# Spreading the dense layers of a batch quarter over more jobs of the next quarter

### Which function is being tuned?

```python
e = jnp.stack([tbl_0[ids[:, 0]], ..., tbl_39[ids[:, 39]]], axis=1)   # 2048 x 40 x 64
p = e[:, rowidx]                                                      # 780 pairs (row < col)
q = e[:, colidx]
z = jnp.einsum('bie,fie,bif->bi', p, param, q)                        # 2048 x 780
h = jnp.concatenate([z, dense_ctx], axis=1)                           # + 16 dense columns
h = jnp.maximum(h @ W_top1 + b_top1, 0.0)                             # 796 -> 512
h = jnp.maximum(h @ W_top2 + b_top2, 0.0)                             # 512 -> 256
y = h @ W_top3                                                        # 256 -> 1
```

### What does the change do?

The halves of the first layer move from jobs 13 to 34 to jobs 13 to 55 of the next quarter, the second layer from 44 and 49 to 60 and 65, the third from 56 to 70. So that `z` is still there when it is read, `z_t` gets eight slots, used in turn, in place of seven; the space comes from `y_row`, which now lies in a row of `h2`, and the wait for the store of `y` moves to the first writer of `h2`. The transposes of pairs 8 to 13 move by one or two jobs.

```diff
+Z_SLOTS = 8
...
-    if p < 10:
-        return t * JOBS + (-14, -10, -9, -5, 0, 3, 7, 11, 23, 24)[p]
+    if p < 14:
+        return t * JOBS + (-14, -10, -9, -5, 0, 3, 7, 11, 22, 23, 36, 44, 58, 63)[p]
     return t * JOBS + START[G] - 12 + 4 * h
...
 def h1_position(t, m, part):
-    return (t + 1) * JOBS + (13, 19, 25, 31)[m] + 3 * part
+    return (t + 1) * JOBS + (13, 25, 38, 50)[m] + 5 * part
...
 def h2_position(t, m):
-    return (t + 1) * JOBS + 44 + 5 * m
+    return (t + 1) * JOBS + 60 + 5 * m
...
 def y_position(t):
-    return (t + 1) * JOBS + 56
+    return (t + 1) * JOBS + 70
...
-        z_t = sb("z_t", [P, KT, QB])
+        z_t = sb("z_t", [P, Z_SLOTS, QB])
...
-        y_row = sb("y_row", [1, QB])
...
+        y_row = h2[0:1, 0, :]
...
+        def z_slot(t, z_block):
+            return (t * KT + z_block) % Z_SLOTS
...
             def relu_h2(t, m):
                 act.wait_ge(x_ready, x_number["h2", t, m] + 1)
+                if m == 0 and t > 0:
+
+                    act.wait_ge(y_stored, t * DMA)
...
             def copy_y(t):
                 act.wait_ge(x_ready, x_number["y", t, 0] + 1)
-                if t > 0:
-                    act.wait_ge(y_stored, t * DMA)
...
-                nc.scalar.activation(z_t[rows, z_block, :], z_ps[rows, :], ACT.Copy).then_inc(z_copied, 1)
+                nc.scalar.activation(z_t[rows, z_slot(t, z_block), :], z_ps[rows, :], ACT.Copy).then_inc(z_copied, 1)
...
-                    mm = nc.tensor.matmul(to, w1_sb[:, k, m * P:m * P + P], z_t[:, k, :],
+                    mm = nc.tensor.matmul(to, w1_sb[:, k, m * P:m * P + P], z_t[:, z_slot(t, k), :],
```

More of the change, by code:

```diff
@@ L384, in load_dense @@
             def load_dense(t):
-                act.dma_start(z_t[DENSE_ROW:P, LAST, :], dense_t[:, t * QB:t * QB + QB]).then_inc(dense_loaded, DMA)
+                act.dma_start(z_t[DENSE_ROW:P, z_slot(t, LAST), :], dense_t[:, t * QB:t * QB + QB]).then_inc(dense_loaded, DMA)
             def copy_pair(t, p):
@@ L405, in copy_y @@
                 act.wait_ge(x_ready, x_number["y", t, 0] + 1)
-                if t > 0:
-                    act.wait_ge(y_stored, t * DMA)
-                nc.scalar.activation(y_row[:], x_ps[0:1, :], ACT.Copy).then_inc(x_taken, 1)
+                nc.scalar.activation(y_row, x_ps[0:1, :], ACT.Copy).then_inc(x_taken, 1)
                 act.wait_ge(x_taken, x_number["y", t, 0] + 1)
-                act.dma_start(out[:, t * QB:t * QB + QB], y_row[:]).then_inc(y_stored, DMA)
+                act.dma_start(out[:, t * QB:t * QB + QB], y_row).then_inc(y_stored, DMA)
             def copy_z(t, b):
@@ L443, in _ @@
                                      ).then_inc(tail_taken, 1)
+            act.wait_ge(y_stored, (QUARTERS - 1) * DMA)
             for m in range(H2 // P):
@@ L448, in _ @@
             act.wait_ge(tail_ready, H1 // P + H2 // P + 1)
-            act.wait_ge(y_stored, (QUARTERS - 1) * DMA)
-            nc.scalar.activation(y_row[:], x_ps[0:1, :], ACT.Copy).then_inc(y_copied, 1)
+            nc.scalar.activation(y_row, x_ps[0:1, :], ACT.Copy).then_inc(y_copied, 1)
             act.wait_ge(y_copied, 1)
-            act.dma_start(out[:, (QUARTERS - 1) * QB:], y_row[:]).then_inc(y_stored, DMA)
+            act.dma_start(out[:, (QUARTERS - 1) * QB:], y_row).then_inc(y_stored, DMA)
             act.wait_ge(y_stored, QUARTERS * DMA)
```

### Where does the old version spend its time?

The page is one execution under the profiler, slowest core; times in us unless marked ns, Lnnn a source line. Parts: engine busy times, 40 slices in busy tenths (PEclk is TensorE's granted clock), DMA queues, the critical chain, the costliest instruction groups (busy, mean ns, idle before and its releaser), DMA issues.

```text
span 1279.4 us, 15067 instructions
## 1 busy us (share of the span) xinstructions
PE 1213.6 (95%) x6016; PEld 427.6 (33%) x6016; DVE 935.3 (73%) x840; ACT 84.5 (7%) x137; POOL 756.9 (59%) x767
## 2 busy tenths in 40 slices
PE   1379999999999999999999999999999999999999
PEld 0123333333333333333333333333333333333333
DVE  0248888989854688898864578988885568899970
ACT  0000000000100000000010000000011000000001
POOL 6777757577643567776763447777764355773310
PEclk9879999999999999999999999999999999999999
DMA  3244359998955789998995569999995477998840
GB/s 85 61 131 110 84 133 202 217 199 190 226 127 125 162 183 204 205 209 189 221 204 108 126 150 208 206 219 196 203 213 126 109 172 174 214 197 201 187 108 0
DMA packets 74684, 210.56 MB, mean 165 GB/s; under 512 B 20020, under 2 KB 20404, under 8 KB 60536
## 3 DMA queue, kind: packets, MB, share of 16 engines
q0 software_dynamic: 36176, 135.31, 54.7%
q1 hardware_dynamic: 38304, 74.15, 18.4%
q10 hardware_dynamic: 136, 0.14, 0.0%
HBM read 76.35 MB, written 0.01 MB: 60 GB/s over the span
## 4 chain that ended last, share of the span: by engine, by line
PE 85%; POOL 6%; DMA 4%; DVE 2%; issue 2%; DVEq 0%; ACT 0%; POOLq 0%
PE u L517 49%; PE z_ps L543 19%; PE x_ps L554 6%; POOL nat L358 6%; PE x_ps L496 3%; PE u L512 3%; DMA w_sb<-in_w_chunks 2%; DVE prod L473 2%; PE u L554 2%; PE x_ps L560 2%; DMA prod<-prod 1%; PE u L519 1%; PE u L611 1%; PE x_ps L566 0%; POOL prod L378 0%
## 5 line engine op out<-in xcount | busy, mean ns | idle before, releaser
L473 DVE TENSOR_TENSOR prod<-u,emb_t 128x1024 f32<-128x1024 f32 x720 | 835.2, 1218 | 227.9 <-PE u L519 225.3
L517 PE MATMUL u<-q_sb,w_sb 64*128 64x512 f32 x1520 | 735.1, 613 | 3.9 <-DMA w_sb<-in_w_chunks 2.9
L519 PE MATMUL u<-q_sb,w_sb 64*128 64x512 f32 x1520 | 735.5, 614 | 0.0
L358 POOL DMA_INDIRECT nat<-in_tbl,ids_sb x640 | 618.3, 966 | 197.1 <-issue 194.2
L517 PEld LDWEIGHTS u<-q_sb,w_sb 64*128 64x128 f32 x1520 | 262.1, 187 | 415.2 <-issue 248.5
L543 PE MATMUL z_ps<-prod,four 128*32 128x512 f32 x1952 | 272.3, 600 | 2.8 <-DVE prod L484 1.5
L519 PEld LDWEIGHTS u<-q_sb,w_sb 64*128 64x128 f32 x1520 | 262.1, 188 | 0.0
L374 POOL DMA_DIRECT2D prod<-prod x109 | 105.8, 971 | 252.4 <-DVE prod L473 233.8
L543 PEld LDWEIGHTS z_ps<-prod,four 128*32 128x32 f32 x1952 | 52.5, 108 | 171.7 <-issue 97.6
L496 PE MATMUL x_ps<-ident,nat 128*128 128x128 f32 x320 | 55.3, 298 | 56.8 <-DMA nat<-in_tbl,ids_sb 56.8
L394 ACT ACTIVATE q_sb<-x_ps 128x512 f32<-128x512 f32 x80 | 47.8, 598 | 648.6 <-PE x_ps L496 623.5
(11 more groups left out here) (24 smaller groups left out, 136.9 us busy)
## 6 DMA issues: line engine op xcount, KB each, us to landing
prod<-prod POOLq DMA_DIRECT2D x109, 1024.0 KB, 8.4
w_sb<-in_w_chunks SPq DMA_DIRECT2D x160, 320.0 KB
emb_t<-q_sb SPq DMA_DIRECT2D x288, 64.0 KB
nat<-in_tbl,ids_sb POOLq DMA_INDIRECT x640
w_sb<-in_w SPq DMA_DIRECT2D x1, 1792.0 KB, 7.9
w_sb<-in_w SPq DMA_DIRECT2D x1, 512.0 KB, 8.4
ids_sb<-in_ids SPq DMA_DIRECT2D x1, 240.0 KB, 4.4
z_t<-in_dense_t ACTq DMA_DIRECT2D x4, 32.0 KB, 2.0
```

The source lines that it names most:

```text
L358: nc.gpsimd.indirect_dma_start(out=nat[:, g % NAT_SLOTS, b, f, :], out_offset=None, in_=tables[2 * p + f], in_offset=bass.IndirectOffsetOn ...
L473: nc.vector.tensor_tensor(prod[:, slot, :, :], u[:, j % U_SLOTS, :, :], emb_t[:, g, half:half + 1, :].to_broadcast([P, 2, QB]), ALU.mult). ...
L517: nc.tensor.matmul(u[:, j % U_SLOTS, 0, :], w[0:E, :], q_sb[0:E, q_slot(t, p), :], start=True, stop=True)
L519: nc.tensor.matmul(u[:, j % U_SLOTS, 1, :], w[E:P, :], q_sb[E:P, q_slot(t, p), :], start=True, stop=True).then_inc(u_ready, 1)
```

### How long did it take before?

| | before |
|---|---|
| median of 3 runs | 1281.28 us (1280.82 to 1281.7) |
| profiled execution, its time | 1281.14 us |
| profiled execution, its span | 1279.4 us |
| TensorE busy | 1213.6 us (95%) |
| VectorE busy | 935.3 us (73%) |
| GpSimd busy | 756.9 us (59%) |
| ScalarE busy | 84.5 us (7%) |
| first layer in the job loop, L554, 168 matmul instructions | 78.5 us busy |

### What happened to the run time?

The kernel needs nearly the same time, 0.17% less.

The kernel after takes 1279.85 us (median of 20 runs, 1278.94 to 1280.82) against 1281.95 us of the kernel before in 20 runs: a ratio of 0.9983, 95% interval 0.9976 to 0.9989. It is faster by about 2 us. The profiled execution took 1280.63 us, span 1278.8 us.

A forecast was written before the change was run, and what follows sets the result against it. The prediction took TensorE to bound the kernel where the change acts, with no matrix work removed. Its terms summed as 1281.3 - 1.0 - 1.6 + 0.3 = 1279.0 us, range 1275.0 to 1282.0.

The forecast's parts named there:

- The first term: TensorE's shown waits, 2.9 us for weight chunks: layers reaching job 70 let loads catch up, about 1 us less.
- The second term: Some 0.05 us a job lost exchanging u slots with VectorE; layers near about 24 jobs a quarter regain 1.6 us.
- The third term: One more shape switch a quarter and the transpose at job 44 right behind a layer cost about 0.3 us.
- The way to the other side: Jobs 13 to 34 draw weight chunks sooner, 5.9 us of waits double, 1287 us; slower by over 0.2% given 0.09.

### Why was the prediction right, and where its sum was not?

**The total.** Forecast were 1279.0 us and a range from 1275 to 1282; measured were 1279.85 us against 1281.95 (ratio 0.9983), within 0.2% of the kernel before, the outcome that was given 0.47. The main cause of the gain is that TensorE no longer waits once a quarter, at job 74, for a weight chunk: 1.20, 1.10 and 0.84 us in one trace before, 1.35, 1.82 and 1.00 in another, nothing after. Two costs of the change give 2 us of that back: in each of three quarters one more run of u matmuls between two other kinds of matmul (0.20 us) and two runs of five jobs (0.47 us).

**The first term: about 1 us less from weight chunks, as the later layers let the loads catch up.** The mechanism was right, the size a third: the trace listed 2.9 us of such waits, all at the place that the late layers now cover, and all of it went, 3.1 to 4.2 us by the starts of the matmuls. The prediction took off 1 us without a reason for leaving two thirds in place. In the second quarter the chunk landed 9.91 us after its issue before, with TensorE already waiting for it; after the change it took 6.26 us and landed 10.2 us ahead of its use. The layers that matter are the second and third: moved alone, they took the kernel to 1277.70 us. Moving only the two transposes at jobs 60 and 64, so that SyncE issued the load 1.9 us sooner, did nothing (ratio 1.0002). And the load was late because SyncE issued it behind four copies that spread a pair's embeddings to `emb_t`, at 468.90 us, five microseconds after the first of them: issued in front of them, with all layers where they were, the kernel took 1278.27 us. In the traces the copies' packets run mostly in the gap between two accumulating folds of 1024 KB; behind the copies the chunk missed that gap, in front of them it made it (no run moved the folds).

**The second term: 0.05 us of every job lost to VectorE, of which spreading the layers gets back 1.6 us.** This step failed, in size and in sign. The 39 us for 30 jobs were read rightly (38.79 us in the trace), but the estimate of 37.6 us for pure matrix work was too low, and what was left over was put down to VectorE. By what runs of each kind take elsewhere in the trace, these jobs need 25.8 us of u, 1.8 us for its breaks, 9.5 us of z sums and 1.2 us of transposes, 38.3 us; only 0.52 of the 38.79 us are more than that, and 0.43 of them sit in a single run of six jobs. With VectorE's work per unit job halved, the kernel fell by 5.4 us and not by the 27 us that 0.045 us in each of 600 jobs would make. What VectorE does cost stands in runs of five and six jobs without a break, and spreading the first layer makes such runs: two of five jobs a quarter, 0.47 us, so 1.4 us in three quarters. With the first layer back in its old place and the second and third as in the kernel after, the time was 1278.45 us, 1.4 us lower.

**The third term: 0.3 us for one more change of shape a quarter and for the transpose right behind a layer.** One run of u more a quarter is there and costs 0.20 us, 0.6 us in three quarters. The transpose behind the layer waits for nothing: all twenty groups of four transposes of a quarter take the same 0.585 to 0.589 us. Term and measurement agree within 0.3 us.

**The way to the other side** (jobs 13 to 34 run sooner into full queues and double the 5.9 us of waits, of which the earlier trace rows shows 4.4, 1287 us) did not come: no wait for a chunk is left in the trace after.

Put together with what was measured, the sum is -3.1 to -4.2 for the chunks, +1.4 for VectorE and +0.6 for the breaks, so -1.1 to -2.2 us, beside -2.1 measured. The forecast of -2.3 came out near it by luck: a gain that was taken too small and a gain that is a loss cancelled.

### What carries over to other kernels?

When an engine is full from end to end, moving its work brings nothing by itself; look for what the order of the work costs. Here that was first a load that stood behind copies with a later deadline in one issuing list (three lines moved, so that it stands in front, gave 3.8 us), and then the breaks between kinds of matmul: placing each piece where a break is anyway, and keeping runs at four jobs; both together took 1282 us to 1260 us with the same 6016 matmul instructions. To see such costs, time runs from start to start and fit them against their length; idle and busy time hide them.

### What did the runs show of the hardware?

- A change between the 64-row u matmuls, the 32-column z matmuls and the full-size layers cost about 0.1 us each way here: pairs of u start 0.43 us apart within a run, 0.53 us behind the first pair, and 0.52 us lie between the last pair and the next kind. A run of u so carried 0.20 us, a layer piece 0.20 us and a z burst 0.14 us. The Trainium skill says, in "TensorEngine Tiling (Array Packing)", section "Key Properties", that changing the tiling mode drains TensorE; these runs fit that and put a number to it, and moving the pieces so that fewer changes remain gave the time back at that number (14 runs of u fewer and three of six jobs cut, 4.17 us a quarter). What the 0.1 us are made of was not tried: the first weight load of a run of u starts together with its matmul (both at 542.03 us), and the next ones start one matmul ahead.
- Issuing a DMA from SyncE took from 0.33 us (a weight chunk issued ahead of the copies at 464.95 us) to 1.85 us (the last of four copies, at 467.00 us in the kernel before) in the same stretch; four copies of a pair took 4.2 to 5.3 us there. A transfer that is listed behind them is issued late by all of that.
- From issue to landing one and the same load of 320 KB took 9.91 us before, 11.76 us when issued 1.9 us sooner behind the copies, 7.74 us in front of them and 6.26 us in the kernel after. In the traces the chunk's packets run mostly outside the folds of 1024 KB that GpSimd issues: from 463 to 468 us, with four copies issued, GpSimd's queue moved 0.92 MB and SyncE's nothing. No run moved the folds.
